# A head, not a component m, in each group of 32 stack rows, and normalised rows loaded batch by batch

### What is the reference?

```python
def xattn(q, k, v, ...):            # B=8, S=128, dm=512, H=16, M=4, dk=8
    qh, kh, vh = proj(q, Wq, bq), proj(k, Wk, bk), proj(v, Wv, bv)   # each (b, H, s, dk, M)
    qh, kh, vh = interfere(qh), interfere(kh), interfere(vh)         # mixes the M components in a head
    scores = einsum('bhqdm,bhkdm->bhqkm', qh, kh) / sqrt(dk)
    weights = softmax(scores, axis=3)
    out = einsum('bhqkm,bhkdm->bhqdm', weights, vh)
    return out.reshape(b, s, dm) @ Wo.T + bo
x = x + xattn(layernorm(x), ctx, ctx, ...)
x = x + (silu(layernorm(x) @ Wg.T) * (layernorm(x) @ Wu.T)) @ Wd.T   # d_ff = 1376
```

### What was edited?

A group of 32 stack rows holds a head of four (head modulo 4) instead of a component m; the free dimension of a stack then runs over the four groups of heads u and the four components. The two heads of a step's first score products sit in two row groups and fill one PSUM bank each, those of the second products in the other two, and the two semaphores between the halves of a step are gone. The columns of the key and query projections, the maxima and the shifts are laid out accordingly. The normalised rows are stored by batch, contiguous in a partition; they are read back in eight loads, the first three batches at step 45 and the fourth at step 50 (before: four batches at once at step 49). The second weight load goes from step 50 to 52, the first split from 50 to 53.

```diff
 GROUPS = H // 4
+ROWGROUPS = H // GROUPS
 RING = 3
...
-LOADS = (49, 50, 57, 60, 67, 69, 73)
-
-SPLITS = ((50, 55, 56), (57, 58, 59), (60, 65, 66), (66, 67, 68), (70, 71, 72), (75, 75, 75), (76, 76, 76))
-
-X2_LOAD = 49
+LOADS = (49, 52, 57, 60, 67, 69, 73)
+
+SPLITS = ((53, 55, 56), (57, 58, 59), (60, 65, 66), (66, 67, 68), (70, 71, 72), (75, 75, 75), (76, 76, 76))
+
+X2_LOADS = (45, 45, 45, 50)
...
                 place(t + LAST[name], name, b)
-    place(X2_LOAD, "x2_load", 0)
+    for b, g in enumerate(X2_LOADS):
+        place(g, "x2_load", b)
     for j, g in enumerate(LOADS):
...
         sem = lambda n: ctx.enter_context(nc.semaphore(n))
-        scr = nc.dram_tensor("stack_scratch", [2, 2, M, PARTS, DK, H, S], F32, kind="Internal").ap()
-        x2d = nc.dram_tensor("x2_scratch", [2, P, KB, B * S], F32, kind="Internal").ap()
+        scr = nc.dram_tensor("stack_scratch", [2, 2, ROWGROUPS, PARTS, DK, GROUPS, M, S], F32, kind="Internal").ap()
+        x2d = nc.dram_tensor("x2_scratch", [2, B, P, KB, S], F32, kind="Internal").ap()
         x1d = nc.dram_tensor("x1_scratch", [B, S, D], F32, kind="Internal").ap()
...
         rstd = sb("rstd", [P, 1])
-        mx = sb("mx", [P, M, H])
-        nm = sb("nm", [P, 2, M, 4], F32R)
+        mx = sb("mx", [P, H, M])
+        nm = sb("nm", [P, 2, 4, M], F32R)
         nmT = [sb(f"nmT{i}", [2 * M * 4, S], F32R) for i in range(2)]
...
         x2 = [None, None]
-        x2[0] = [sb(f"x2{p}0", [P, KB, TOK], F32R) for p in "HL"]
+        x2[0] = [sb(f"x2{p}0", [P, TOK // S, KB, S], F32R) for p in "HL"]
         fin = [[sb(f"fin{i}{k}", [P, D]) for k in range(3)] for i in range(2)]
         for j in range(4):
             block_of_weights(j, range(6))
         block_of_weights(4, range(2))
-        x2[1] = [sb(f"x2{p}1", [P, KB, TOK], F32R) for p in "HL"]
+        x2[1] = [sb(f"x2{p}1", [P, TOK // S, KB, S], F32R) for p in "HL"]
         block_of_weights(4, range(2, 6))
...
                 eng.wait_ge(act_done, ACTED[j])
+
+        def turned(w, cols):
+
+            if w == VW:
+                return cols.rearrange("p (m d h) -> p m d h", m=M, d=DK)
+            return cols.rearrange("p (y u m) -> p y u m", u=GROUPS, m=M)
+
+        def mixed_columns(w, cols):
+
+            if w == VW:
+                return cols.rearrange("p (h d m) -> p m d h", h=H, d=DK)
+            return cols.rearrange("p (u y m) -> p y u m", u=GROUPS, m=M)
...
-            def load_x2(half):
+            def load_x2(b):
+                half, t = divmod(b, TOK // S)
+                sp.wait_ge(x2_written, 32 * (b + 1))
                 for p in range(2):
-                    sp.dma_start(x2[half][p][:, :, :].bitcast(F32), x2d[p, :, :, half * TOK:half * TOK + TOK]
-                                 ).then_inc(x2_in[half], 16)
+                    sp.dma_start(x2[half][p][:, t, :, :].bitcast(F32), x2d[p, b]).then_inc(x2_in[half], 16)
...
-                            sp.wait_ge(stack_in[w][(b - 2) % RING], 16 * M * ((b - 2) // RING + 1))
+                            sp.wait_ge(stack_in[w][(b - 2) % RING], 16 * ROWGROUPS * ((b - 2) // RING + 1))
                         for part, src in enumerate(((kqH, kqL, kqH), (kqH, kqH, kqL))[w]):
-                            sp.dma_start(scr[w, b % 2, :, part].rearrange("m d h t -> (d h) m t"),
+                            sp.dma_start(scr[w, b % 2, :, part].rearrange("q d u m t -> (d u m) q t"),
                                          src[w][:, :, :].bitcast(F32)).then_inc(stack_written[w], 16)
...
                             sp.wait_ge(b_ready, PAIRS * (b - RING + 1))
-                        for m in range(M):
-                            sp.dma_start(st[SLOT * m:SLOT * m + RROWS, :, :].rearrange("p h t -> p (h t)").bitcast(F32),
-                                         scr[w, b % 2, m].rearrange("s d h t -> (s d) (h t)")
+                        for q in range(ROWGROUPS):
+                            sp.dma_start(st[SLOT * q:SLOT * q + RROWS, :, :, :].rearrange("p u m t -> p (u m t)").bitcast(F32),
+                                         scr[w, b % 2, q].rearrange("s d u m t -> (s d) (u m t)")
                                          ).then_inc(stack_in[w][r], 16)
...
                         for p, src in enumerate((x2H, x2L)):
-                            sp.dma_start(x2d[p, :, :, b * S:b * S + S], src[:, :, :].bitcast(F32)
+                            sp.dma_start(x2d[p, b], src[:, :, :].bitcast(F32)
                                          ).then_inc(x2_written, 16)
...
                     if j[0] == "x2_load":
-
-                        multiplied(sp, "proj", QW, B - 1)
-                        sp.wait_ge(x2_written, 32 * 4)
-                        load_x2(0)
+                        if b == 0:
+                            multiplied(sp, "proj", QW, B - 1)
+                        load_x2(b)
             load_weights(len(SPLITS))
-            sp.wait_ge(x2_written, 32 * B)
             sp.wait_ge(b_ready, B * PAIRS)
-            load_x2(1)
+            for b in range(TOK // S, B):
+                load_x2(b)
             for j in range(len(SPLITS) + 1, FB):
...
                         pool.wait_ge(wo_low, 1)
-                        pool.memset(Kst[slot(1)][:, :, :].bitcast(F32), 1.0).then_inc(ones_set, 1)
+                        pool.memset(Kst[slot(1)][:, :, :, :].bitcast(F32), 1.0).then_inc(ones_set, 1)
                     if j[0] == "shift":
                         u = j[2]
                         q = GROUPS * j[1] + u
                         ended(pool, *j)
                         for p in range(2):
-                            pool.dma_start(Qst[slot(j[1])][RROWS + p:P:SLOT, 4 * u:4 * u + 4, :].bitcast(F32),
+                            pool.dma_start(Qst[slot(j[1])][RROWS + p:P:SLOT, u, :, :].bitcast(F32),
                                            nmT[q % 2][4 * M * p:4 * M * (p + 1), :].bitcast(F32)).then_inc(nm_in[q % 2], 16)
...
                         multiplied(act, *j)
-                        high(WH[w][:, k, :].rearrange("p (m d h) -> p m d h", m=M, d=DK),
-                             ps.rearrange("p (h d m) -> p m d h", h=H, d=DK))
+                        high(turned(w, WH[w][:, k, :]), mixed_columns(w, ps))
                     if j[0] == "Wo":
...
                     for k in range(2):
-                        dve.tensor_reduce(mx[:, 2 * k:2 * k + 2, 2 * i:2 * i + 2],
-                                          PS[:, k, :].rearrange("p (m h t) -> p m h t", m=2, h=2),
+                        dve.tensor_reduce(mx[:, 2 * i + k, :], PS[:, k, :].rearrange("p (m t) -> p m t", m=M),
                                           AX.X, ALU.max, negate=True).then_inc(max_ready, 1)
                     if i % 2:
                         q = g // 2
-                        mine = mx[:, :, 2 * i - 2:2 * i + 2]
+                        mine = mx[:, 2 * i - 2:2 * i + 2, :]
                         dve.wait_ge(max_ready, 2 * g + 2)
...
                     if not up and j == 0:
-                        pe.wait_ge(x2_in[half], 32)
+                        pe.wait_ge(x2_in[half], 32 * (TOK // S))
                     pe.wait_ge(ffw_low, 3 * j + 1 + up)
                 last = product(PS[0:mj, GUBANK[n][up], :], lambda p, i: W[p][j][:, i * mj:i * mj + mj],
-                               lambda p, i: x2[half][p][:, i, :], KB, part)
+                               lambda p, i: x2[half][p][:, :, i, :], KB, part)
                 if part is None or part.stop == KB:
...
                         for w in range(2):
-                            pe.wait_ge(stack_in[w][b % RING], 16 * M * (b // RING + 1))
+                            pe.wait_ge(stack_in[w][b % RING], 16 * ROWGROUPS * (b // RING + 1))
                     since(pe, max_ready, 2 * g)
...
                     since(pe, exp_ready, 2 * e)
-                for half in range(2):
+                for m in range(M):
                     if first:
                         Q, K = Qst[slot(b)], Kst[slot(b)]
-                        if half:
-                            pe.wait_ge(a_half, g + 1)
                         for h in range(2):
-                            for bank in range(2):
-                                r0 = SLOT * (2 * bank + half)
-                                last = pe.matmul(PS[:, bank, (2 * half + h) * S:(2 * half + h + 1) * S],
-                                                 Q[r0:r0 + RROWS, 2 * i + h, :], K[r0:r0 + RROWS, 2 * i + h, :],
-                                                 start=True, stop=True, tile_position=(r0, 0))
-                        last.then_inc((a_half, a_ready)[half], 1)
+                            u, q = divmod(2 * i + h, ROWGROUPS)
+                            last = pe.matmul(PS[:, h, m * S:m * S + S], Q[SLOT * q:SLOT * q + RROWS, u, m, :],
+                                             K[SLOT * q:SLOT * q + RROWS, u, m, :],
+                                             start=True, stop=True, tile_position=(SLOT * q, 0))
```

(43 more changed lines are left out.)

### What does the profiler show before the change?

The page is one execution under the profiler, slowest core; times in us unless marked ns, Lnnn a source line. Parts: engine busy times, 40 slices in busy tenths (PEclk is TensorE's granted clock), DMA queues, the critical chain, the costliest instruction groups (busy, mean ns, idle before and its releaser), DMA issues. The chain is left out here.

```text
span 475.9 us, 9138 instructions
## 1 busy us (share of the span) xinstructions
PE 432.9 (91%) x3596; PEld 332.5 (70%) x3596; DVE 268.1 (56%) x523; ACT 171.0 (36%) x373; POOL 56.0 (12%) x98
## 2 busy tenths in 40 slices
PE   4878689999999999999099999999999999999997
PEld 4775556677777777767066766777887888888875
DVE  3665467777888887885156874666452223331222
ACT  2342115554545555554136555434241111111110
POOL 6001022111211222121011200000000000000000
PEclk9999879899999999999559999999999999999999
DMA  7567487665677677557922512448602000500002
GB/s 227 193 151 173 129 180 171 143 167 143 169 194 166 172 162 196 150 156 195 318 61 76 154 44 67 140 134 289 180 0 90 1 0 1 176 2 0 1 0 88
DMA packets 68394, 60.20 MB, mean 126 GB/s; under 512 B 7200, under 2 KB 56352, under 8 KB 66816
## 3 DMA queue, kind: packets, MB, share of 16 engines
q1 hardware_dynamic: 66304, 59.08, 45.9%
q0 software_dynamic: 2048, 0.54, 0.6%
HBM read 38.09 MB, written 20.97 MB: 124 GB/s over the span
## 5 line engine op out<-in xcount | busy, mean ns | idle before, releaser
L716 DVE TENSOR_REDUCE mx<-PS 128x4 f32<-128x512 f32 x128 | 82.4, 685 | 36.2 <-PE PS L916 35.2
L553 ACT ACTIVATE PT<-PS 128x512 f32<-128x512 f32 x128 | 69.5, 595 | 89.8 <-PE PS L927 89.8
L916 PE MATMUL PS<-Kst,Qst 24*128 24x128 f32 x512 | 58.5, 307 | 21.5 <-DVE mx L716 14.0
L916 PEld LDWEIGHTS PS<-Kst,Qst 24*128 24x128 f32 x512 | 40.0, 192 | 54.4 <-issue 25.3
L509 POOL DMA_DIRECT2D Qst<-nmT x64 | 36.8, 579 | 184.2 <-ACT nmT L518 184.0
L927 PE MATMUL PS<-Qst,Kst 26*128 26x128 f32 x512 | 57.8, 305 | 0.3
L693 DVE SCALAR_TENSOR_TENSOR cin<-xin,PS 128x512 f32<-128x512 f32 (+1 forms) x22 | 15.1, 688 | 59.3 <-ACT xin L538 59.2
L927 PEld LDWEIGHTS PS<-Qst,Kst 26*128 26x128 f32 x512 | 39.3, 189 | 2.8 <-issue 1.5
L946 PE MATMUL PS<-PT,Vpad 128*32 128x128 f32 x1024 | 39.4, 285 | 0.4 <-ACT reg L560 0.4
L538 ACT ACTIVATE xin<-PS 128x512 f32<-128x512 f32 (+1 forms) x22 | 13.1, 598 | 66.3 <-PE PS L852 64.3
L852 PE MATMUL PS<-x2H,gH 128*128 128x512 f32 (+1 forms) x88 | 35.1, 399 | 1.1 <-DVE kq L701 0.7
(11 more groups left out here) (124 smaller groups left out, 794.4 us busy)
## 6 DMA issues: line engine op xcount, KB each, us to landing
stack_scratch<-kqH SPq DMA_DIRECT2D x32, 256.0 KB, 3.0
Kst<-stack_scratch SPq DMA_DIRECT2D x32, 192.0 KB
Qst<-stack_scratch SPq DMA_DIRECT2D x32, 192.0 KB
stack_scratch<-kqL SPq DMA_DIRECT2D x16, 256.0 KB, 3.2
fin<-in_WgT_dram SPq DMA_DIRECT2D x10, 256.0 KB, 3.6
fin<-in_WuT_dram SPq DMA_DIRECT2D x10, 256.0 KB, 3.8
fin<-in_WdT_dram SPq DMA_DIRECT2D x10, 256.0 KB, 4.8
xin<-in_x_dram SPq DMA_DIRECT2D x8, 256.0 KB, 6.3
```

What stands on the lines that cost most here:

```text
L553: act.activation(PT[e % PTN][:, k, :, :], PS[:, 2 + k, :].rearrange("p (c t) -> p c t", c=4), ACT.Exp, scale=DK ** -0.5).then_inc(exp_read ...
L716: dve.tensor_reduce(mx[:, 2 * k:2 * k + 2, 2 * i:2 * i + 2], PS[:, k, :].rearrange("p (m h t) -> p m h t", m=2, h=2), AX.X, ALU.max, negat ...
L916: last = pe.matmul(PS[:, bank, (2 * half + h) * S:(2 * half + h + 1) * S], Q[r0:r0 + RROWS, 2 * i + h, :], K[r0:r0 + RROWS, 2 * i + h, :], ...
```

### What were the times without the change?

| | |
|---|---|
| time, median of 3 runs | 476.69 us (475.81 to 478.29) |
| the profiled execution's own time | 477.74 us |
| its span | 475.9 us |
| TensorE busy | 432.9 us (91%) |
| VectorE busy | 268.1 us (56%) |
| ScalarE busy | 171.0 us (36%) |
| mean busy share of the 16 DMA engines, queue q1 | 45.9% |
| first score products, L916, x512 | 58.5 us busy, idle before 21.5 us |
| second score products, L927, x512 | 57.8 us busy, idle before 0.3 us |

### Faster or slower?

The edit saved 5.2% of the run time.

| | before | after |
|---|---|---|
| time, median | 476.78 us (475.81 to 478.29, 4 runs) | 452.62 us (448.27 to 454.23, 4 runs) |
| ratio after to before | | 0.948, 95% interval 0.940 to 0.955 |
| span of the profiled execution | 475.9 us | 446.5 us |
| TensorE busy | 432.9 us | 411.5 us |
| VectorE busy | 268.1 us | 266.2 us |

The change made the kernel 24.2 us faster. The profiled execution after is the fastest of its four; the others have spans of 449.6 to 452.4 us, so the traces differ by 29.4 us where the medians differ by 24.2.

What follows compares the result with a forecast made beforehand. The prediction took TensorE to bound the attention stage until about 225 us. From 476.7 us it took 11 for shorter steps, 12.6 for the hole and 5 for the clock, and added 2 for a remaining wait: about 450 us, 442 to 462.

Steps and rivals of the forecast that it cites:

- the bound of the attention stage: Attention stage, until about 225 us: TensorE sets the pace, busy 39.2 of 40 us from 160 to 200 us, VectorE 33.0.
- the thin gain: Score products of each attention step: 0.18 us given back a step over 69 steps, 12 us at most, counted as 11.
- enough of its time was free: VectorE in the attention steps: reductions start earlier and a sixth of its time is free, so TensorE keeps setting the pace.
- The cause of the hole: TensorE's 12.56 us standstill near 226 us: the first feed-forward weight load, behind 2 MB of normalised rows, holds up ScalarE 12.05 us.
- What stays of the hole: Near 226 us: some 2 us may stay as a shorter wait, weights sharing queues with stack writes and the last rows.
- The hole and its clock: Near 226 us: the 12.6 us standstill closes, and 5 us come back from the low granted clock behind it.
- The feed-forward stage: Stage behind the hole, 155 us: TensorE's own work, forecast to stay unchanged.
- the strongest way to slower: Feed-forward products a tenth slower from reading rows in four pieces, TensorE's wait moved to stack loads: about 480 us; slower 0.03.

### Why was the prediction right, and where its steps were off?

**The main causes.** The kernel became faster by 24.2 us, 476.8 to 452.6, through two separate things. With the head layout alone (no waits between the halves of a step's score products) it took 462.4 us, 14.8 less than the kernel before. With the schedule part alone (normalised rows stored by batch and read earlier, second weight load and first split of weights later) it took 466.5 us, 10.8 less. With the two waits put back into the changed kernel it took 466.1 us, no less than with the schedule part alone, so the new layout gains nothing while the waits stay. And with one number changed, the first split of feed-forward weights at step 53 instead of 50, the kernel before took 463.5 us in one run, where it had been 477.2, and the kernel with the head layout alone took 453.8 us in four runs, where it had been 462.4.

**Where the stage is bound.** The prediction took TensorE for the bound of the attention stage, and so a shorter chain on TensorE for a shorter step. That held: 0.33 us less in a step's score products came out as 0.24 us less of step in the traces. From step 18 to step 50 the five kernels that have the waits took 109.7 to 110.1 us, and the three without took 102.3 to 102.4.

**The size of the thin gain, 11 us forecast.** This term was too small: the layout alone gave 14.8 us. The prediction counted 0.18 us a step, from one hand-over of 0.34 us between the halves of a step replaced by the 0.16 us between two fours (a four is one score product in each of the four row groups). Without the wait the third and fourth fours follow at 0.11 us, not 0.16, and the value products come 0.21 instead of 0.26 us behind the last, so the products take 0.59 instead of 0.92 us. What keeps the step from giving back all 0.33 us is, by the trace, VectorE, of which the prediction said that enough of its time was free; this was not tried alone. From 80 to 200 us TensorE waits for its biased projections in the kernel after, in the view of its waits:

```profile
PE PS L1011 <- DVE kq L786: 3.8, 9, 0.6
```

Before, the same wait was 0.9 us in 4 from 80 to 220 us. Three microseconds over some 40 steps are the missing 0.08 us a step. From 160 to 200 us VectorE is now busy 34.4 of 40 us, before 33.0.

**The cause of the hole.** In the kernel before TensorE stood still for 12.56 us near 226 us, and its row names a reduction. The prediction read behind it rightly: the reduction was held back by VectorE's and ScalarE's split of the first weights, and that by the load. VectorE in the timeline before:

```profile
236.03 0.69 DVE L677 TENSOR_TENSOR gL<-fin,gH 128x512 fp32r<-128x512 f32 x1 [12.27 <-ACT gH L531]
...
237.24 1.28 DVE L716 TENSOR_REDUCE mx<-PS 128x4 f32<-128x512 f32 x2
```

But the prediction gave the closing to two moves together, the normalised rows earlier and the split later. The runs tell them apart. The split alone at 53 gave all of it (steps 50 to 56 in 21.9 us, with the schedule part whole 21.8, before 34.9). The rows alone, with the split left at 50, gave half: 471.0 us, with a wait of 6.8 us left at the split. And the head layout with the split at 53, without the earlier rows, took 453.8 us against 452.6 of the whole change.

**What stays of the hole, 2 us forecast.** This term was too small, and its error offsets that of the first. The hole and its clock were put at 12.6 + 5 = 17.6 us, 15.6 of them to come back; the schedule part gave 10.8, and the six steps of the traces 13.2 with about 1.5 us of them from the shorter products. From 208 to 230 us of the kernel after, TensorE's waits add up to 3.6 us. From 215 to 220 us the granted clock was 0.50 with 4.8 us of TensorE work, which I estimate at some 2 us more, as a product of 512 columns follows at 0.43 us there and at 0.23 otherwise. That is about 5.6 us left, where the prediction left 2. It named the wrong place for them: the split does not wait any more, but smaller transfers are waited for. The loads still share the queues, full from 210 to 225 us (DMA share 1.00 to 1.05): the residual rows took 9.3 us to land and VectorE waited 1.8 us for them, and TensorE 0.94 us for VectorE. The other two waits, 1.04 us up to 211.82 and 1.47 us up to 225.73 us, are for the shift rows (the maxima with their sign turned, 8 KB a transfer), for which the kernel has TensorE wait in every second step. GpSimd issued them in pairs:

```profile
203.80 1.12 POOL L522 DMA_DIRECT2D Qst<-nmT  x2 [4.97 <-ACT nmT L531]
...
216.71 1.13 POOL L522 DMA_DIRECT2D Qst<-nmT  x2 [5.46 <-ACT nmT L531]
```

The second of each pair, issued at about 204.4 and 217.3 us, took 7.4 and 8.4 us to land, which is at about 211.8 and 225.7 us, where the waits end. This link is read from the times and the kernel's code; it was not tried alone.

**The feed-forward stage.** Forecast unchanged, and it was; the strongest way to slower, that reading the rows in four pieces slows its products, did not happen. The group of the page after, mean ns of one as before:

```profile
L861 PE MATMUL PS<-x2H,gL 128*128 128x512 f32 (+1 forms) x88 | 34.4, 391 | 0.0
```

**The sum.** It was 26.6 us of gain against 24.2 measured, with one term 3.8 us too small and another 4.8 us too large; corrected, it is the 25.6 us to which the two parts alone add up. That the total came out within 3 us is partly luck: the two errors nearly cancel.

### What carries over to other kernels?

When small products lie side by side in row groups, give each group its own bank for the whole step. The layout that makes a wait needless is worth its trouble where the engine sets the pace: a wait between two halves of a step's small products made them 0.33 us longer here and the step 0.24 us, in nearly every one of the 69 steps. And where engines work through a fixed list, a job that waits for a load stops everything behind it: look first at where the job stands in the list, and only then at what can be moved out of the load's way. Here one number, three steps later, gave what a new storage and an earlier load did not add to.

### What did the runs show of the hardware?

- Of fours of products of 24 or 26 rows and 128 columns, one to each row group, the second starts 0.13 to 0.17 us behind the first and the next ones 0.11 us apart, at a granted clock of 1.00. A wait of TensorE for its own last product makes 0.33 to 0.34 us of it, in the kernel before, in the one with the schedule part alone and in the changed one with the waits put back.
- TensorE's clock fell without a long standstill. In the kernel after TensorE was busy 3.02 us of 210 to 215 us, with waits of 1.04 and 0.94 us, and from 215 to 220 us the granted clock was 0.50, its level of 1.2 GHz.
- A transfer of 8 KB can take as long as one of 1 MB. The shift rows, issued by GpSimd, landed in 3.4 us (median, 160 to 200 us of the kernel before) and in up to 8.4 us while SyncE's loads filled the queues in the kernel after. The Trainium skill says in DMA: Bandwidth & Descriptors, section Issuing engines are not separate DMA queues, that DMAs of several issuing engines run on the same 16 DMA engines and interleave. The trace agrees: the six shift transfers issued from 203 to 218 us of the kernel after, beside SyncE's loads, took 4.3 to 8.4 us.
- Executions of one kernel scatter by up to 6 us. The changed kernel has spans of 446.5, 449.6, 452.1 and 452.4 us at mean granted clocks of 0.981 to 0.970; the kernel before has 473.6 to 476.9 in one set of seven runs and 471.0 to 477.4 in another. In the traces of kernels with the same work there, the stretch in front of step 18 differs by up to 2.9 us and steps 18 to 50 by less than 0.1. Why was not looked into.
